# Sorting pairs instead of rows ahead of a layer of experts

**Profiler page.** The page is one execution under the profiler, slowest core; times in us unless marked ns, Lnnn a source line. Parts: engine busy times, 40 slices in busy tenths (PEclk is TensorE's granted clock), DMA queues, the critical chain, the costliest instruction groups (busy, mean ns, idle before and its releaser), DMA issues.

```text
span 1004.7 us, 23423 instructions
## 1 busy us (share of the span) xinstructions
PE 926.3 (92%) x6586; PEld 678.4 (68%) x6587; DVE 508.1 (51%) x1587; ACT 500.7 (50%) x1412; POOL 281.3 (28%) x466
## 2 busy tenths in 40 slices
PE   4799999999999999999999999986199999999994
PEld 2566666666666666666666666653189999999993
DVE  3567677666777677767767677743211111111110
ACT  1445655555555655565555655541145455544551
POOL 2223333333333333333333333221102121221211
PEclk9999999999999999999999999976589999999998
DMA  4222232223222232222121112530301112111110
GB/s 139 77 57 82 68 100 79 81 65 87 84 83 72 69 102 74 80 66 64 50 63 44 57 51 63 172 146 9 119 27 56 52 47 58 44 54 48 49 52 13
DMA packets 30489, 70.45 MB, mean 70 GB/s; under 512 B 4978, under 2 KB 13697, under 8 KB 30210
## 3 DMA queue, kind: packets, MB, share of 16 engines
q1 hardware_dynamic: 23874, 53.43, 17.8%
q0 software_dynamic: 6016, 15.68, 5.0%
q10 hardware_dynamic: 576, 1.05, 0.3%
HBM read 56.72 MB, written 14.32 MB: 71 GB/s over the span
## 4 chain that ended last, share of the span: by engine, by line
PE 75%; DVE 7%; issue 4%; ACT 4%; DMA 1%; SPq 1%; POOL 0%; DVEq 0%; ACTq 0%; POOLq 0%
PE pair L674 13%; PE bank L685 12%; PE pair L499 8%; PE bank L527 7%; PE bank L428 5%; PE pair L485 5%; PE bank L397 4%; PE bank L441 3%; DVE arena L998 3%; PE pair L491 3%; PE bank L512 3%; PE bank L545 3%; ACT mem L778 2%; PE bank L388 2%; PE pair L500 2%
## 5 line engine op out<-in xcount | busy, mean ns | idle before, releaser
L717 ACT ACTIVATE arena<-bank 128x224 f32<-128x224 f32 (+7 forms) x387 | 147.9, 407 | 274.9 <-PE bank L388 96.7
L674 PEld LDWEIGHTS pair<-arena 128*128 128x128 f32 x1120 | 134.8, 197 | 6.2 <-issue 4.5
L674 PE MATMUL pair<-arena 128*128 128x128 f32 x1120 | 135.3, 280 | 3.9 <-ACT arena L717 3.9
L685 PE MATMUL bank<-mem,arena 128*128 x560 | 126.8, 379 | 0.4 <-ACT arena L907 0.4
L1295 POOL TENSOR_SCALAR_AFFINE_SELECT mem<-arena 112x896 bf16<-112x896 f32 x64 | 64.8, 1012 | 193.2 <-DVE arena L998 168.5
L388 PE MATMUL bank<-ident,arena 112*128 112x112 f32 (+4 forms) x736 | 98.2, 260 | 16.5 <-DVE arena L939 13.1
L685 PEld LDWEIGHTS bank<-mem,arena 128*128 128x128 f32 x560 | 103.7, 190 | 13.6 <-issue 0.6
L907 ACT ACTIVATE arena<-pair,arena 128x128 f32<-128x128 f32 x280 | 76.2, 384 | 63.3 <-PE bank L685 61.4
L388 PEld LDWEIGHTS bank<-ident,arena 112*128 112x128 f32 (+4 forms) x736 | 75.8, 131 | 42.3 <-issue 33.7
L499 PE MATMUL pair<-arena 65*125 65x448 f32 x192 | 96.1, 583 | 4.6 <-POOL neg_diagx L1304 4.6
L1369 POOL DMA_INDIRECT out_x<-out_row,out_token x35 | 34.7, 993 | 213.1 <-DVE out_token L1241 206.9
(11 more groups left out here) (140 smaller groups left out, 1465.2 us busy)
## 6 DMA issues: line engine op xcount, KB each, us to landing
arena<-in_ctx SPq DMA_DIRECT2D x32, 375.0 KB
ctxT<-in_ctxT SPq DMA_DIRECT2D x32, 375.0 KB, 3.0
mem<-in_w SPq DMA_DIRECT2D x20, 512.0 KB, 6.5
mem<-in_w SPq DMA_DIRECT2D x2, 3072.0 KB, 12.4
arena<-sorted_x POOLq DMA_DIRECT2D x35, 129.0 KB, 2.4
arena<-sorted_x SPq DMA_DIRECT2D x35, 128.0 KB, 2.1
mem<-in_x SPq DMA_DIRECT2D x32, 112.0 KB, 5.8
sorted_x<-pad SPq DMA_DIRECT2D x5, 257.0 KB, 4.7
```

The costliest lines, as they stand in the source:

```text
L674: mm = pe.matmul(hT_ps[odd][:, k, :], w1_now[:, c, P * k:P * k + P], xsT[:, c, :], start=(c == 0), stop=(c == KC - 1))
L685: mm = pe.matmul(y_ps, hidT[:, k, :], w2[:, e, FC + k, :], start=False, stop=(k == FC - 1))
L717: return act.activation(dst, src, ACT.Copy)
```

**Starting point.**

- median of 3 runs: 1000.08 us (997.93 to 3157.01)
- profiled execution: its time / its span: 1006.32 us / 1004.7 us
- PE busy: 926.3 us (92%)
- DVE busy: 508.1 us (51%)
- ACT busy: 500.7 us (50%)
- POOL busy: 281.3 us (28%)

**Reference program.**

```python
x = x + attn(layernorm(x))
x = x + xattn(layernorm(x), ctx, mask)
# the experts, on n = layernorm(x)
gates = softmax((n @ w_red) @ normalized(wg).T)
idx = argmax(gates);  score = gates[idx]
h = gelu(n @ w1[idx] + b1[idx])        # 256 -> 1024
x = x + score * (h @ w2[idx] + b2[idx])  # 1024 -> 256
```

**Change tried.** Each batch's normalized and residual rows go to device memory in token order (`x3_rows`, `x_rows`), stored by SyncE, and `apply3` of the next batch waits for these stores. Only a pair (token, gate) is scattered to its sorted slot in `sorted_m`, which is filled ahead with a token number past the end, so no pads are stored later. An expert tile reads its 128 pairs and gathers its rows by two indirect DMAs of GpSimd. The second bias is added by VectorE to the residual, from a copy of `b2` on all partitions. Twelve products without use stand before the first tile, and on ScalarE the weight copy stands before the wait for the turned rows.

```diff
@@ SyncE
+            def rows_out(b):
+                sp.wait_ge(Z["dve_x3"], b + 1)
+                plain(sp)
+                sp.dma_start(x3_rows[bass.ds(b * T, T), :], xn3[:]).then_inc(Z["row_sent"], 16)
+                sp.dma_start(x_rows[bass.ds(b * T, T), :], x[:, b, :]).then_inc(Z["row_sent"], 16)
...
+            with sp.Fori(3, EMPTY_PIECE + 1) as b:
                 context(b)
                 context_rows(b + 1)
                 tokens(b + 2)
                 weights(b - 1)
+                rows_out(b - 3)
...
-            with sp.Fori(0, E // 2) as e:
-                end = sp.value_load(base_i[0:1, bass.ds(e, 1)], min_val=0, max_val=E * REGION - P)
-                sp.dma_start(sorted_x[bass.ds(end, P), :], pad[:]).then_inc(Z["pad_sent"], 16)
...
-                sp.dma_start(xs[:], sorted_x[bass.ds(at, P), 0:D]).then_inc(Z["f_xs"], 16)
...
+                sp.dma_start(metas[:, bass.ds(j, 1), :].rearrange("p o c -> p (o c)"), sorted_m[bass.ds(at, P), :])\
+                  .then_inc(Z[done], 16)
@@ TensorE
             def down(j, e):
                 pe.wait_ge(Z["f_out"], j)
-                pe.matmul(y_ps, pick[:, e, :], bias_rows[:, :], start=True, stop=False)
...
+            for k in range(WARM):
+                pe.matmul(hT_ps[1][:, k % FC, :], ident[:, :], ident[:, :], start=True, stop=True)
             tile_turn(0)
@@ ScalarE
-            def row_residual(b):
...
-                copy(row[:, D:2 * D], x[:, b, :]).then_inc(Z["row_act"], 1)
...
             def tile_copy(j):
-                act.wait_ge(Z["f_xT"], j + 1)
                 if not (isinstance(j, int) and j == 0):
                     act.wait_ge(Z["f_h"], 2 * j)
+                copy(w1_now[:, 1, :], w1[:, expert(j), 1, :]).then_inc(Z["f_w_act"], 1)
+                act.wait_ge(Z["f_xT"], j + 1)
                 copy(xsT[:], xsT_ps).then_inc(Z["f_xsT"], 1)
-                copy(w1_now[:, 1, :], w1[:, expert(j), 1, :]).then_inc(Z["f_w_act"], 1)
@@ VectorE
             def apply3(b):
                 dve.wait_ge(Z["pe_x3T"], b)
+                if not isinstance(b, int) or b > 0:
+                    dve.wait_ge(Z["row_sent"], 32 * b)
                 norm_apply(b, 2, xn3, "dve_x3")
-                dve.tensor_copy(mean_rstd3[:, b, 0:1], mv[:, 2, 0:1])
-                dve.tensor_copy(mean_rstd3[:, b, 1:2], rs[:, 2, 1:2]).then_inc(Z["dve_keep3"], 1)
...
+                dve.scalar_tensor_tensor(xrb[:], b2[:, e, :], now[:, 1:2], xr[:], ALU.mult, ALU.add)\
+                   .then_inc(Z["f_pre"], 1)
                 dve.wait_ge(Z["f_y"], j + 1)
...
+                dve.scalar_tensor_tensor(out_row[:], y_ps, now[:, 1:2], xrb[:], ALU.mult, ALU.add)\
+                   .then_inc(Z["f_out"], 1)
@@ GpSimd
-                pool.indirect_dma_start(out=sorted_x,
+                pool.indirect_dma_start(out=sorted_m,
                                         out_offset=bass.IndirectOffsetOnAxis(ap=slot_i[:, 0:1], axis=0),
...
+            with pool.Fori(0, TILES - 3) as j:
+                gather(j + 3)
+                gather_rest(j + 1)
                 send(j)
-                rest_load(j + 1)
```

More of the change, by code:

```diff
@@ L28 @@
 REGION = B * T + P
-ROW = 2 * D + 2
+SLOTS = E * REGION + P
+PER = SLOTS // P
 BIG = 2.0 ** 100
@@ L32 @@
 PIECES = 20
+WARM = 12
 WE = 2 * KC * F
@@ L80, in sem @@
             return ctx.enter_context(nc.semaphore(name))
-        sorted_x = nc.dram_tensor("sorted_x", [E * REGION + P, ROW], F32, kind="Internal").ap()
+        x3_rows = nc.dram_tensor("x3_rows", [B * T + P, D], F32, kind="Internal").ap()
+        x_rows = nc.dram_tensor("x_rows", [B * T + P, D], F32, kind="Internal").ap()
+        sorted_m = nc.dram_tensor("sorted_m", [SLOTS, 2], F32, kind="Internal").ap()
         mem = sb("mem", [P, EARLY + SELF + B * D])
@@ L95, in decoder @@
         token = sb("token", [P, B + 1], I32)
-        mean_rstd3 = sb("mean_rstd3", [T, B, 2])
-        bias_rows = sb("bias_rows", [P, D], BF16)
         b1 = sb("b1", [P, E, FC])
-        pick = sb("pick", [P, E, P], BF16)
         small = sb("small", [P, 64])
@@ L105, in decoder @@
         out_row = sb("out_row", [P, D])
-        out_token = sb("out_token", [P, 1], I32)
-        row = sb("row", [T, ROW])
-        pad = sb("pad", [P, ROW])
+        index = sb("index", [P, 1], I32)
+        index_r = sb("index_r", [P, 1], I32)
+        now = sb("now", [P, 2])
+        meta = sb("meta", [T, 2])
         logits = sb("logits", [T, E])
@@ L204, in decoder @@
         wo = sb("wo", [P, KC, D])[:]
[L206 to L210, removed]
+        EMPTY_AT = EARLY - 1024
+        empty = mem[:, EMPTY_AT:EMPTY_AT + 2 * PER].rearrange("p (n c) -> p n c", c=2)
+        zeros = mem[:, EMPTY_AT + 512:EMPTY_AT + 512 + D]
         used[0] = 0
@@ L220, in decoder @@
         tile_row = carve(1, [36])
-        base_i = carve(1, [E], I32)
         tile_e_i = carve(1, [36], I32)
@@ L224, in decoder @@
         xs = carve(P, [D])
-        xr = carve(P, [D + 2])
+        xr = carve(P, [D])
+        xrb = carve(P, [D])
+        metas = carve(P, [TILES, 2])
+        b2 = carve(P, [E, D])
+        gelu_warm = carve(1, [2])
         xsT = carve(P, [KC, P])
@@ L265, in s @@
             return S_[name]
-        names = ["ld_const", "ld_w", "ld_x", "ld_ctxn", "ld_ctxT", "ld_mask", "ld_early", "ld_late", "zero_ready",
+        names = ["ld_const", "ld_w", "ld_x", "ld_ctxn", "ld_ctxT", "ld_mask", "ld_early", "ld_late",
                  "ones_ready", "weights_ready", "setup_dve", "setup_pe", "setup_pool", "setup_act",
@@ L274, in decoder @@
                  "dve_st2", "dve_st1", "dve_st3", "dve_xn2", "dve_xn1", "dve_enc", "dve_logit", "dve_krope",
-                 "act_vx", "act_kraw", "dve_x2", "dve_keep3", "c_rope", "c_krope", "c_x1", "c_enc",
+                 "act_vx", "act_kraw", "dve_x2", "c_rope", "c_krope", "c_x1", "c_enc",
                  "pool_v1", "pool_r1", "pool_v2", "pool_r2", "pool_v3", "pool_r3", "pool_vc", "pool_rc", "pool_D",
@@ L278, in decoder @@
                  "gate_max", "gate_diff", "gate_cand", "gate_best", "gate_onehot", "act_gate", "pe_count", "dve_place",
-                 "c_place", "row_dve", "row_act", "row_sent", "g_base", "g_table", "pad_ready", "pad_sent",
-                 "setup_norm", "c_setup", "c_bias", "c_table", "c_pool", "ld_bias", "bias_parts", "bias_sent",
-                 "pick_ready",
+                 "c_place", "meta_ready", "meta_sent", "row_sent", "g_table", "empty_ready", "empty_sent",
+                 "setup_norm", "c_setup", "c_table", "c_pool", "ld_bias", "ld_b2", "f_m0", "f_m1", "f_m2", "f_ms",
+                 "f_index", "f_index_r", "f_now", "f_pre",
                  "f_xs", "f_xr", "f_xT", "f_xsT", "f_w_dve", "f_w_act", "f_b1", "f_h", "f_gelu", "f_y", "f_out", "f_sent"]
@@ L302, in _ @@
             sp.dma_start(small[0:E, 16:32], a["wg"]).then_inc(Z["ld_w"], 16)
-            sp.dma_start(pick_f, a["pick"]).then_inc(Z["ld_bias"], 16)
-            sp.dma_start(braw2, a["b2"]).then_inc(Z["ld_bias"], 16)
             sp.dma_start(b1[:], a["b1"]).then_inc(Z["ld_bias"], 16)
@@ L333, in _ @@
             tokens(2)
-            BIAS_PIECE = BIAS_AT // PIECE
-            with sp.Fori(1, BIAS_PIECE + 1) as b:
+            sp.wait_ge(Z["empty_ready"], 1)
+            sp.dma_start(sorted_m.rearrange("(p n) c -> p n c", p=P), empty).then_inc(Z["empty_sent"], 16)
+            sp.dma_start(x3_rows[B * T:B * T + P, :], zeros).then_inc(Z["empty_sent"], 16)
+            sp.dma_start(x_rows[B * T:B * T + P, :], zeros).then_inc(Z["empty_sent"], 16)
+            for b in range(1, 3):
                 context(b)
@@ L339, in _ @@
                 weights(b - 1)
-            sp.wait_ge(Z["bias_sent"], 48)
-            sp.wait_ge(Z["pick_ready"], 1)
-            with sp.Fori(BIAS_PIECE + 1, PIECES + 1) as b:
+            EMPTY_PIECE = EMPTY_AT // PIECE
+            with sp.Fori(3, EMPTY_PIECE + 1) as b:
                 context(b)
@@ L346, in _ @@
                 weights(b - 1)
+                rows_out(b - 3)
+            sp.wait_ge(Z["empty_sent"], 48)
+            with sp.Fori(EMPTY_PIECE + 1, PIECES + 1) as b:
+                context(b)
+                context_rows(b + 1)
+                tokens(b + 2)
+                weights(b - 1)
+                rows_out(b - 3)
             with sp.Fori(PIECES + 1, B - 2) as b:
@@ L350, in _ @@
                 tokens(b + 2)
+                rows_out(b - 3)
             context(B - 2)
             context_rows(B - 1)
-            sp.wait_ge(Z["row_dve"], x_over)
-            sp.wait_ge(Z["row_act"], x_over)
+            rows_out(B - 5)
+            sp.wait_ge(Z["row_sent"], 32 * x_over)
             sp.dma_start(mem[:, EARLY + SELF:E * WE], a["w"][:, EARLY + SELF:E * WE]).then_inc(Z["ld_late"], 16)
             context(B - 1)
+            rows_out(B - 4)
+            rows_out(B - 3)
+            rows_out(B - 2)
@@ L370, in _ @@
-            sp.wait_ge(Z["g_table"], 1)
[L371 to L375, removed]
```

(155 more changed lines are left out.)

**Forecast.** TensorE was taken to bound both parts, with VectorE close behind in the decoder loop. The sum was 1000 + 76 + 20 + 20 - 12, about 1105 us, range 1000 to 1190 us.

**After the run.** Change in run time: +22.4%.

The changed kernel takes 1221.93 us (median of 4 runs, 1219.85 to 1223.16) against 999.0 us before: a ratio of 1.2236, 95% interval 1.2203 to 1.227. A single run of the kernel before at 3157.01 us is left out of this ratio. The forecast was 1105 us with a range to 1190 us: the right way, and about half of the loss.

What follows compares the result with a forecast made beforehand.

Steps and rivals of the forecast that it cites:

- the wait: Decoder loop: `apply3` waits for the previous batch's stores, landing near 337.4 behind weights; VectorE waits 5.1 us, 4.2 on the path.
- The 18 batches with a piece of weights: Decoder batches whose stores follow a 512 KB piece of weights: 4.2 us each on the path, +76 us.
- ten batches without one: About ten decoder batches whose stores follow no piece of weights: half the wait taken for each, +20 us.
- the 0.9 us of hiding: Decoder loop: GpSimd's diagonal ready at 335.59, wanted by TensorE at 336.50, so 0.9 us of VectorE's wait is hidden.
- the term for the clock, 20 us: Pauses may lower TensorE's granted clock, as those after the last batches do: +20 us, an estimate.
- the expert part, -12 us: Expert tiles: about 4 us gained without the bias product, and -8 us for pads, pair load, first gather and warm-up together.
- the pads' place: Expert part: the pads' 5.05 us go; load of pairs and first gather replace them; with warm-up products, -8 us together.
- all further gathers: Expert tiles: gathers after the first hide behind 7 us of products per tile.
- the bias product: Expert part: it goes, 0.11 us on the chain, about 4 us over 35 tiles.
- The rival named in the prediction: Decoder row stores do not queue behind weights, land about 2 us after issue; only expert gains left, near 985 us; faster 0.13.

**Why the prediction was wrong.**

**The main cause of the loss** is the order of SyncE's issues: the stores of each batch's rows were put behind context, tokens and weights, and landed about 5 us after VectorE needed their buffer for the next batch. TensorE then stood still, 105.0 us in all, and behind nearly every pause it ran at half clock for a while. With the same stores issued at the head of SyncE's iteration, 0.6 us after their rows were written instead of 23.5 us, and nothing else changed, the kernel went from 1221.9 to 1014.5 us: 207.4 us of a loss of 222.9 us against the kernel before.

**Right: the wait, and by luck its size.** The prediction had the second store land near 7.4 us after the issue of the weights, VectorE wait 5.1 us and TensorE 4.2 us. In an iteration of the changed kernel it landed 7.0 us after that issue, VectorE waited 4.70 us and TensorE 4.34 us. The 18 batches with a piece of weights were put at 76 us, and their pauses add up to 76.9 us; ten batches without one were put at 20 us, and ten such pauses add up to 24.8 us. All of TensorE's waits for the diagonal are 105.0 us, against 96 us. But the 0.9 us of hiding that the prediction subtracted were misread: it took the diagonal as due at 336.50 us, at a later product of the group, while the code waits for it ahead of the whole group, which began at 335.64 us, 0.05 us after the diagonal was ready. What makes TensorE's wait 0.4 us shorter than VectorE's is mostly a wait of `cross_max` for a product, 0.31 us before and gone after. So two errors, in the landing and in the hiding, nearly cancel. The stores do queue: the second takes a median of 5.7 us to land when a piece of weights was issued just ahead of it (200 to 420 us of the changed kernel), 4.4 us in the batches without one, behind loads of context and tokens (640 to 800 us). Issued at the head of the iteration, 3.5 us behind the last piece of weights, it takes 3.6 us, and 1.9 us where there is no piece. The Trainium skill, "DMA: Bandwidth & Descriptors", section "Queues, rings and completion order", says that each DMA engine takes the descriptors of a ring in order; these four medians agree with it.

**Wrong: the term for the clock, 20 us.** It was named, but sized without working it out. Behind each of the 18 pauses of 4.0 to 4.8 us the granted clock was 0.50 to 0.57 over 8 us of unbroken work, and behind nine of the ten pauses of 2.2 to 3.1 us it was 0.60 to 0.80 over the next 8.4 to 9.0 us. In one iteration the work from the first product after the pause to the turn of the next rows took 11.7 us (405.18 to 416.87), where it had taken 6.6 us before (335.73 to 342.31): 5.1 us more than at the full clock, beside the pause of 4.24 us. With useless products in the pause, so that TensorE had work while it waited, the granted clock stayed at 1.00 (300 to 640 us) and the kernel took 1141.8 us: 80.1 us less, though VectorE's wait was unchanged. That is four times the term. If instead the 105.0 us of pauses are taken from the 207.4 us that came back with the early stores, 102.4 us are left for the clock. The rows to size it were there: in the kernel before, the page's clock falls to 7, 6 and 5 tenths in the last batches, where TensorE has pauses, and the first products of the experts took 6.61 us after a pause instead of 3.57 us (start us, us, what):

```profile
726.58 6.61 PE pair L674 x32
...
744.53 3.57 PE pair L674 x32
```

The Trainium skill, "TensorE: Matmul & The Clock Gate", section "HAM oscillation — how this bites in real kernels", describes a kernel that waits for a DMA in each tile, so that each tile starts at half clock; this case agrees, with 0.50 to 0.57 behind those 18 pauses and 8 tenths in most slices of the decoder part.

**Wrong: the expert part, -12 us.** What follows the decoder part took 22.5 us longer than before. The prediction let the load of the pairs and the first gather take the pads' place and hid all further gathers behind products. It missed that the fourth tile waits for the last of 35 loads of pairs, which SyncE issued in 50.85 us, and that the bias load stands behind them too; TensorE stood still for 32.4 us. When each tile waited for its own pairs only and the bias load went ahead of most of them, the kernel took 1189.1 us, 32.8 us less. Beside that gap the expert part gains about what was said: with this repair and the early stores together it is 11.2 us shorter than before, of which the bias product gave 0.11 us a tile (7.24 us instead of 7.35 us). At the very end the change loses some of it: the last scatter starts 6.7 us after the last product down (1201.23 to 1207.96 us) against 1.5 us before (992.11 to 993.56 us), as the last tile copies its pair only when the scatter before it has landed.

**The sum.** Starting from 980.1 us with the stores early and each tile waiting for its own pairs, the wait for all pairs adds 34.4 us (1014.5 us), the late stores 127.3 us as far as they act with the pauses filled (1141.8 us), and the clock 80.1 us (1221.9 us). Of the 127.3 us, a part is that the useless products outlast the shorter pauses: they take 4.18 us, and ten pauses in batches without weights were 24.8 us together. An estimate from these figures is 10 * 4.18 - 24.8 = 17 us, which would go to the clock; it was not measured. Why the decoder part is some 10 us shorter than before once the stores are early (697.4 us to the last counting product against 707.8 us, one traced execution each, good to a few us) was not isolated either: an iteration takes 20.2 instead of 20.4 us, and the change takes a normalization, two copies and the copy of the residual out of it.

The rival named in the prediction, stores that do not queue and land about 2 us after issue, is refuted for the place where the change put them, where the second took 5.7 us. At the head of the iteration it takes 1.9 us where no piece of weights goes ahead and 3.6 us where one does, and VectorE, which needs the buffer 19 us later, waits for neither.

**What to carry to other kernels.**

When a store frees a buffer, look at where its issue stands in the issuing engine's program, how long after the data it comes, and compare its landing with the time at which the buffer's next writer is due: moving two lines to the head of the loop was worth 207 us here, without another buffer. When a wait will make TensorE stand still in every iteration, size the clock by rows at half clock and add it to the pause, as it can be of the same order (80 to 102 us beside 105 us here). A wait on the total of many small transfers costs the time to issue them all (50.85 us here); let each user wait for its own.

**What the runs showed of the hardware that I had not expected.**

TensorE stayed at the 1.2 GHz level for about 9 us after a pause of 4.2 us, though it was busy for 98 to 100% of that time (405.1 to 414.0 us), and pauses of 2.2 to 3.1 us were followed by the lower level too, nine times of ten (0.60 to 0.80 over the next 8.4 to 9.0 us). With 18 products on unused data in each pause the granted clock stayed at 1.00 from 300 to 640 us, and in an iteration with a pause of that length they cost no time, as the diagonal came 0.34 us after the last of them. SyncE's loads at an address read from a table took about 1.5 us each to issue, 35 of them 50.85 us, though each moves only 1 KB.
